# The attention scatter of a four-stage graph network: one fp32 product, or two fp32r products of a split operand

### What is the reference?

```python
def _gat_head(node_feats, W, a, src, dst, N):
    h = node_feats @ W                      # 128 channels a head, 2 heads
    s_l, s_r = h @ a[0, :C], h @ a[0, C:]
    logits = s_l[src] + s_r[dst]
    e = exp(-leaky_relu(logits, 0.2))
    row_sum = segment_sum(e, src, N)
    h_prime = segment_sum(e[:, None] * h[dst], src, N)
    return elu(h_prime / row_sum[:, None])
x = x + concatenate([head1, head2], axis=1)
```

### What was edited?

The one-hots for the scatter and two new arrays, `wh` and `wl`, are fp32r. ScalarE rounds `w` into `wh`, VectorE subtracts to get `wl`, and the scatter multiplies the one-hots by each of them into the same PSUM region. VectorE's subtraction stands after the accumulate of the group before.

```diff
--- before.py
+++ after.py
@@ -1551,6 +1551,8 @@
     lrelu_ready = sem("att_lrelu_ready")
     e_ready = sem("att_e_ready")
     scaled = sem("att_scaled")
+    high_ready = sem("att_high_ready")
+    low_ready = sem("att_low_ready")
     scattered = sem("att_scattered")
     added = sem("att_added")
     G = GROUP
@@ -1573,7 +1575,9 @@
         got = sb("got", [P, G, ROW], bufs=RB)
         hot16 = sb("hot16", [P, G, LANES], BF16)
         hot_t = sb("hot_t", [LANES, G, P], BF16)
-        hot = sb("hot", [P, G, LANES])
+        hot = sb("hot", [P, G, LANES], F32R)
+        wh = sb("w_high", [P, G, ROW], F32R)
+        wl = sb("w_low", [P, G, ROW], F32R)
         parts = sb("parts", [P, G, HEADS])
         z = sb("z", [P, G, HEADS])
         lrelu = sb("lrelu", [P, G, HEADS])
@@ -1617,12 +1621,13 @@
 
                 def scatter(g, u, wait_added=True):
                     pe.wait_ge(hot_ready, g + 1)
-                    pe.wait_ge(scaled, g + 1)
+                    pe.wait_ge(low_ready, g + 1)
                     if wait_added:
                         pe.wait_ge(added, (g - 1) * UN)
                     for j in range(G):
-                        last = nc.tensor.matmul(s_ps[u][0:LANES, j * UN // G, 0:ROW], hot[u][:, j, :], w[u][:, j, :],
-                                                start=j % (G // UN) == 0, stop=j % (G // UN) == G // UN - 1)
+                        to = s_ps[u][0:LANES, j * UN // G, 0:ROW]
+                        nc.tensor.matmul(to, hot[u][:, j, :], wl[u][:, j, :], start=j % (G // UN) == 0, stop=False)
+                        last = nc.tensor.matmul(to, hot[u][:, j, :], wh[u][:, j, :], start=False, stop=j % (G // UN) == G // UN - 1)
                     last.then_inc(scattered, 1)
 
                 source_scores(0, 0)
@@ -1648,6 +1653,8 @@
                     nc.scalar.activation(hot[u][:], hot16[u][:], ACT.Copy).then_inc(hot_ready, 1)
                     act.wait_ge(lrelu_ready, g + 1)
                     nc.scalar.activation(e[u][:], lrelu[u][:], ACT.Exp, scale=-1.0).then_inc(e_ready, 1)
+                    act.wait_ge(scaled, g + 1)
+                    nc.scalar.activation(wh[u][:], w[u][:], ACT.Copy).then_inc(high_ready, 1)
 
                 for v in range(RB):
                     one_group(v, v % 2, v >= 2)
@@ -1683,6 +1690,10 @@
                                             got[v][:, :, 0:DIM].rearrange("p j (h c) -> p j h c", h=HEADS),
                                             e[u][:].unsqueeze(3).to_broadcast([P, G, HEADS, HEAD_C]), ALU.mult)
                     nc.vector.tensor_copy(w[u][:, :, DIM:ROW], e[u][:]).then_inc(scaled, 1)
+
+                def rows_low(g, u):
+                    dve.wait_ge(high_ready, g + 1)
+                    nc.vector.tensor_tensor(wl[u][:], w[u][:], wh[u][:].bitcast(F32), ALU.subtract).then_inc(low_ready, 1)
 
                 def accumulate(g, u, first=False):
                     tiles = tiles_of(dve, g)
@@ -1703,6 +1714,7 @@
                         stage_idx(g + RB, v)
                     if not start:
                         accumulate(g - 1, 1 - u, first)
+                    rows_low(g, u)
                     if left(g, 1, groups):
                         logits(g + 1, 1 - u, (v + 1) % RB)
```

### What does the profiler show before the change?

One profiled execution on the slowest core, in us unless ns is written; L12 is line 12 of the kernel. 1 busy time (PEld: TensorE's weight loads), 2 busy tenths in 40 slices (PEclk: granted clock), 3 DMA queues, 4 the chain that ended last, 5 costly groups with the idle time before them and its releaser, 6 DMA issues. The chain is left out here.

```text
span 3198.3 us, 54121 instructions
## 1 busy us (share of the span) xinstructions
PE 2348.5 (73%) x14408; PEld 1941.4 (61%) x14409; DVE 1951.0 (61%) x5493; ACT 1141.6 (36%) x2522; POOL 1194.9 (37%) x1158
## 2 busy tenths in 40 slices
PE   0994899999999999999743499997125556554676
PEld 0331788888888888888743388886124434443565
DVE  7997566666566666666683644444445555556773
ACT  0994334343343343434320155554011222212221
POOL 0001555555555555655000011111536676663000
PEclk9997899999999999999875699999567676766787
DMA  0001222222222222223100367675222233225000
GB/s 39 0 0 56 75 72 68 70 74 71 72 69 69 72 71 67 76 69 73 26 0 32 114 235 248 237 246 173 61 72 81 78 88 85 79 83 48 19 8 32
DMA packets 129241, 256.68 MB, mean 80 GB/s; under 512 B 26393, under 2 KB 64326, under 8 KB 128563
## 3 DMA queue, kind: packets, MB, share of 16 engines
q0 software_dynamic: 56480, 145.84, 17.1%
q1 hardware_dynamic: 72708, 110.19, 10.1%
HBM read 238.57 MB, written 17.34 MB: 80 GB/s over the span
## 5 line engine op out<-in xcount | busy, mean ns | idle before, releaser
L455 POOL DMA_INDIRECT edge_ea<-in_edge_attr_dram,edge_edge_idx x332 | 339.8, 1023 | 611.7 <-DVE edge_edge_idx L615 520.8
L578 ACT ACTIVATE edge_whole<-edge_h_ps,edge_b 128x512 f32<-128x512 f32 x332 | 227.3, 685 | 655.5 <-PE edge_h_ps L374 385.1
L1594 POOL DMA_INDIRECT att_got<-head_table,att_idx x352 | 372.0, 1057 | 225.3 <-issue 115.4
L461 POOL DMA_INDIRECT edge_nf<-node_table,edge_node_idx x332 | 359.4, 1082 | 221.0 <-DVE edge_node_idx L618 111.8
L373 PE MATMUL edge_e_ps<-edge_w_low,edge_hid_high 128*128 128x256 f32 x1328 | 375.0, 282 | 7.4 <-issue 7.3
L374 PE MATMUL edge_e_ps<-edge_w_high,edge_hid_high 128*128 128x256 f32 x1328 | 374.1, 282 | 8.3 <-issue 7.9
L372 PE MATMUL edge_e_ps<-edge_w_high,edge_hid_low 128*128 128x256 f32 x1328 | 375.3, 283 | 5.5 <-issue 5.1
L372 PE MATMUL edge_h_ps<-edge_eat_high,edge_w_low 128*128 128x512 f32 x664 | 280.1, 422 | 53.2 <-ACT edge_whole L578 45.6
L631 DVE TENSOR_TENSOR edge_hid_low<-edge_whole,edge_hid_high 128x512 fp32r<-128x512 f32 x332 | 231.8, 698 | 83.0 <-ACT edge_hid_high L583 42.6
L373 PE MATMUL edge_h_ps<-edge_eat_low,edge_w_high 128*128 128x512 f32 x664 | 276.5, 416 | 6.0 <-issue 6.0
L374 PE MATMUL edge_h_ps<-edge_eat_high,edge_w_high 128*128 128x512 f32 x664 | 275.7, 415 | 2.7 <-issue 2.5
(11 more groups left out here) (380 smaller groups left out, 5231.5 us busy)
## 6 DMA issues: line engine op xcount, KB each, us to landing
moe_w<-in_L_ffn_w_dram SPq DMA_DIRECT2D x162, 512.0 KB, 4.8
routed<-moe_out SPq DMA_DIRECT2D x54, 128.0 KB, 6.2
att_got<-head_table,att_idx POOLq DMA_INDIRECT x352
edge_ea<-in_edge_attr_dram,edge_edge_idx POOLq DMA_INDIRECT x332
edge_nf<-node_table,edge_node_idx POOLq DMA_INDIRECT x332
head_table<-hrow_rows SPq DMA_DIRECT2D x1, 2519.5 KB
x<-in_x_dram SPq DMA_DIRECT2D x1, 2500.0 KB
node_table<-edge_table_rows SPq DMA_DIRECT2D x1, 2500.0 KB
```

The costliest lines, as they stand in the source:

```text
L455: nc.gpsimd.indirect_dma_start(ea[u][:, j, :], None, io["edge_attr_256"][:, :], bass.IndirectOffsetOnAxis(ap=edge_idx[u][:, j:j + 1], axis ...
L461: nc.gpsimd.indirect_dma_start(nf[u][:, j, :], None, m.node_table[:, :], bass.IndirectOffsetOnAxis(ap=node_idx[u][:, j:j + 1], axis=0)).th ...
L578: act.activation(whole[c][:], h_ps[:, c % 2, :], ACT.Relu, bias=b1[:, c:c + 1]).then_inc(hid_whole, 1)
L1594: pool.indirect_dma_start(got[v][:, j, :], None, m.head_table[:, :], bass.IndirectOffsetOnAxis(ap=idx[v][:, j:j + 1], axis=0)).then_inc(la ...
```

### How long did it take before?

| what | value |
|---|---|
| median of 3 runs | 3002.51 us (3002.5 to 3002.54) |
| span of the profiled execution | 3198.3 us |
| the attention scatter's first and last matmul in it | 2372.9 and 2935.7 us |
| TensorE busy in the span | 2348.5 us (73%) |
| VectorE busy | 1951.0 us (61%) |
| ScalarE busy | 1141.6 us (36%) |
| GpSimd busy | 1194.9 us (37%) |
| granted TensorE clock, 2400 to 2900 us | 0.68 to 0.74 of full speed |

### Did it help?

The edit cost 0.61% of the run time.

The kernel after took 3020.74 us (median of 4 runs, 3017.96 to 3025.24); the kernel before took 3002.53 us (3002.5 to 3003.15). The ratio is 1.0061, with a 95% interval of 1.0047 to 1.0076.

A forecast was written before the change was run, and what follows sets the result against it. The prediction took GpSimd's gathers to bound the attention loop before, 5.4 us a group, and a scatter-accumulate-subtraction ring after, 5.9 us; 0.5 us on each of 88 groups, about 44 us slower, gave 3045 us, between 2985 and 3095.

The forecast's parts named there:

- the loop before, 5.4 us a group: Attention loop before the change: GpSimd's gathers, 372.0 us with 115.4 us between them, bound it at about 5.4 us a group.
- the new ring: Attention loop after: scatter, accumulate, subtraction, next scatter wait in turn; 5.2 us at full clock, 6.35 at half, 5.9 taken.
- Its step from scatter to accumulate: Attention loop: from the scatter to the accumulate's start, 2.8 us at full clock and 3.95 at half.
- The clock: Attention loop: TensorE's granted clock stays at about 0.7, which puts a group at 5.9 us after the change.
- TensorE gains little.: Scatter products: eight instructions a group before and after; fp32 2.00 us at full clock, 3.80 at half; fp32r 2.26 us.
- The subtraction's 1.22 us: VectorE, attention loop: one more pass over 1,032 numbers, 1.22 us a group, raising its busy time from 3.7 to 4.9.
- The way to the other side: Attention loop: fp32r products without stalls, or little slower at half clock, save some 40 us: 2960 us; faster had chance 0.17.

### Why the prediction had the side right and the size wrong

The forecast was 3045 us, 43 us slower, from a loop of 5.4 us a group before and 5.9 after; measured were 3020.74 against 3002.53 us, 18 us slower. The side was right, but not for the reason given: the forecast had a ring of engines set the loop, and it was GpSimd.

**The main cause.** The attention loop is set by GpSimd's gathers, with and without the change, and a gather that begins while VectorE multiplies or subtracts two SBUF operands has to sit most of that out. Alone it takes 0.95 us, at worst 2.17 us. With the subtraction alone left out the kernel took 3002.71 us, 1.0000 of before, so the subtraction is what the 18 us are. It acts by moving VectorE against GpSimd, so that more gathers meet a VectorE instruction: with it 78 of 352 gathers were stretched and all took 407.9 us; without it 63, and 388.2 us. Those 19.7 us are nearly all of the 22.0 us between the spans of these two profiles. Six variants were profiled: the two kernels, each of them also with the exponentials in PSUM, and the kernel after once without the subtraction and once with the fp32 product put back. Over these the span less the gather time stayed between 2608.9 and 2612.3 us while the span itself went from 2943.9 to 3026.9. Putting the exponentials in PSUM, which leaves the scaling (VectorE's multiplication of the gathered rows) one SBUF operand, gave 52 us back after the change and 47 us before it (2968.93 against 3020.74, and 2950.41 against 2997.32 us).

The Trainium skill, "SBUF — State Buffer", section "Who interferes with whom", says that a VectorE instruction with two SBUF inputs contends with a GpSimd instruction that reads SBUF, and that one with at most one such input, outside VectorE's two-port modes, does not. The traces agree: gathers of up to 2.17 us with two inputs, and none over 1.02 us in the kernel before once one of the scaling's inputs is in PSUM.

**The term that failed: the loop before, 5.4 us a group.** The prediction took it as the gathers' 372.0 us and the 115.4 us between them, from a profile with 196 us of pauses. In that profile 50 gathers were stretched and the mean was 1057 ns. A second profile of the same kernel, without the pauses (span 3011.9 us), had 71 stretched and a mean of 1137 ns, which with the gaps is 507.4 us or 5.8 us a group. The floor was not a constant of GpSimd but depended on VectorE, and the two gather lengths were in the first profile to be seen: single gathers took 0.95 us, the one that began beside a scaling 1.82 us. Its timeline (start us, us, engine, line; idle before):

```profile
2652.12 1.22 DVE L1682 TENSOR_TENSOR att_w<-att_got,att_e 128x1024 f32<-128x1024 f32 x1
...
2652.35 1.82 POOL L1594 DMA_INDIRECT att_got<-head_table,att_idx  x1 [0.30 <-issue]
...
2654.48 0.95 POOL L1594 DMA_INDIRECT att_got<-head_table,att_idx  x1 [0.30 <-issue]
```

**The path that failed: the new ring, 5.2 us at full clock and 6.35 at half, so 5.9.** The loop after did take 5.9 us a group, but not for this reason; that the number met is luck. With three of four gathers left out, and the clock no better, a group took 4.97 us, and in 300 us of that loop VectorE waited for no other engine: so the ring is at most that long, and whether it is even close stays open. Its step from scatter to accumulate was wrong: at half clock 3.95 us was taken over from the fp32 scatter, and the 2.8 us at full clock were not a wait for the scatter: in the group it was read from the scatter ended at 2652.90 us and VectorE's scaling only at 2653.34. The clock was wrong as well. The prediction kept the 0.7 of before, but every profiled kernel with the fp32r products was granted 0.50 in this loop (TensorE was busy for 51 of 100 us, 66 before), and by the prediction's own sum that would have made the ring 6.35 us.

**"TensorE gains little."** This missed. The prediction held eight fp32r products against eight fp32 instructions, and took 2.26 us at full clock as eight times the 282 ns of one product in the edge stage. But the records of such products overlap, so their durations do not add up. The profile that it read shows one starting every 0.12 us:

```profile
902.14 0.28 PE L372 MATMUL edge_e_ps<-edge_w_high,edge_hid_low 128*128 128x256 f32 x1
902.26 0.28 PE L373 MATMUL edge_e_ps<-edge_w_low,edge_hid_high 128*128 128x256 f32 x1
902.38 0.28 PE L374 MATMUL edge_e_ps<-edge_w_high,edge_hid_high 128*128 128x256 f32 x1
```

An estimate from these rows is 7 times 0.12 and 0.28, about 1.1 us for eight at full clock, where the fp32 scatter took 2.0. At half clock, after the change, the first of the eight began at 2505.54 us and the last ended at 2507.60 (2507.18 + 0.42): 2.1 us, where the fp32 scatter took 3.77 us. So TensorE did win some 1.7 us a group at half clock. Most of that came to nothing because TensorE was hardly awaited: VectorE waited 181.9 us for gathers in the second profile of the kernel before and 86.7 us after, and 2.1 and 2.3 us for the scatter. It is not quite nothing: with the subtraction kept and the fp32 product put back the kernel took 3029.45 us, 9 us more than with the fp32r products.

**The subtraction's 1.22 us.** This held: it took 1224 ns. The forecast put all of it into a ring and so on the path; it ate into VectorE's waiting time and cost through GpSimd.

**The way to the other side.** The prediction named two conditions under which the kernel would be some 40 us faster: that the fp32r products are free of the 7 us stalls behind the scatter, or that they take little more at half clock than at full. The stalls went, but they are gone from the second profile of the unchanged kernel before as well: they belonged to the one profiled execution, 196 us longer than the timed ones, and not to the kernel. The other condition came true against the prediction's own number, 2.1 us at half clock where it had 2.26 at full (by the estimate above, full clock would be 1.1), and the loop did not shorten, since the gathers set it.

**What stays open.** Why the phase settles where it does, so that in the kernel after the subtraction began 0.1 to 0.2 us behind a gather's start in 85 of 88 groups and stretched none, was not taken apart. The profiles of the kernel before, without pauses, and of the kernel after differ by 8.3 us and the medians by 18.2. The kernel before spreads over 14.5 us from run to run, and that profile was of a run, 3013.7 us, above all 13 others on that chip. That its 400.4 us of gathers are some 10 us more than in its usual run is what the constant difference between span and gathers suggests, not what a profile shows.

### What carries over to other kernels?

When GpSimd issues indirect gathers back to back, look at the shortest and longest of them: if they differ, VectorE's instructions with two SBUF inputs may be part of the gather's price, and one operand in PSUM removes it: here that was a one-line change worth 47 us. Before you take a floor from a profile, compare its span with the timed runs: here the profile with pauses showed 50 stretched gathers and the one without 71. Look at the starts of pipelined products before you multiply the duration of one. Work added to an engine with idle time can still cost, by where it falls against another engine's instructions.

### What did the runs show of the hardware that was not expected?

- A gather of 128 rows took 0.95 us alone. It took up to 2.17 us if it began beside a VectorE multiplication of 1.22 us with two SBUF inputs: in the kernel after whenever the multiplication was running at the gather's start, its last 0.1 us aside, or began up to 0.11 us behind it, and never when it began later. The subtraction, just as long, stretched gathers that began 0.04 to 0.99 us into it, but none of those that had begun 0.03 to 0.11 us before it. What waits seems to be the gather's beginning, not all of it.
- The wait went one way. All 88 multiplications and 88 subtractions of the kernel after took 1.21 to 1.23 us, also those that began while a gather was under way.
- Between 2300 and 2600 us, in the loop, the granted clock was 0.50 in the four profiled kernels with fp32r scatters, and 0.66 to 0.80 in the three with fp32 scatters; in 100 us TensorE was busy for 50 to 58 us in the former and 64 to 71 in the latter (the profile with pauses aside).
- An fp32r product of 258 columns followed the one before it every 0.23 us at half clock, with weight loads of 330 ns running beside; in the edge stage at full clock products of 256 columns began every 0.12 us, though the record of one is 282 ns long.
- The stretch varies from run to run. 13 runs of the unchanged kernel lay between 2994.71 and 3009.18 us, while its variant with no stretched gather in the profile still spread from 2945.72 to 2955.30 us, so the stretch is not all of the spread.
